# First attention: the products with the values in one piece of 512 query columns, behind both pairs of scores

**Profiler page.** One profiled execution on the slowest core, in us unless ns is written; L12 is line 12 of the kernel. 1 busy time (PEld: TensorE's weight loads), 2 busy tenths in 40 slices (PEclk: granted clock), 3 DMA queues, 4 the chain that ended last, 5 costly groups with the idle time before them and its releaser, 6 DMA issues.

```text
span 898.2 us, 17669 instructions
## 1 busy us (share of the span) xinstructions
PE 727.8 (81%) x7091; PEld 288.0 (32%) x7097; DVE 703.6 (78%) x1221; ACT 575.3 (64%) x1111; POOL 137.6 (15%) x290
## 2 busy tenths in 40 slices
PE   4675899899999885878575999999999999984474
PEld 4332344333433342433320122222222222323364
DVE  7568877797779545777679999999999999764556
ACT  1231677767776656666430799899999889894131
POOL 5132000000000224232310000000000000113402
PEclk9975899999999997989775799999999999998568
DMA  9490011011100000000830010101011000000001
GB/s 282 136 274 32 4 38 40 3 38 38 39 4 3 3 1 1 0 1 31 216 129 13 2 29 12 39 1 38 3 38 37 3 4 3 3 1 1 1 1 47
DMA packets 25549, 35.67 MB, mean 40 GB/s; under 512 B 5705, under 2 KB 12580, under 8 KB 25124
## 3 DMA queue, kind: packets, MB, share of 16 engines
q1 hardware_dynamic: 25468, 34.55, 13.8%
HBM read 20.52 MB, written 14.02 MB: 38 GB/s over the span
## 4 chain that ended last, share of the span: by engine, by line
DVE 52%; PE 29%; ACT 7%; POOL 6%; issue 4%; DMA 1%; SPq 0%; POOLq 0%; ACTq 0%; another core or an unknown queue 0%; DVEq 0%
DVE nmax L1027 24%; DVE nmax_far L1027 19%; PE ps L1381 6%; PE ps L1353 4%; PE ps L1328 3%; ACT probs L774 3%; PE ps L1298 2%; POOL rstd L531 1%; PE ps L1405 1%; PE ps L1362 1%; DVE bn L924 1%; PE ps L1592 1%; DMA OS<-masks_in 1%; PE ps L1625 1%; PE ps L1452 1%
## 5 line engine op out<-in xcount | busy, mean ns | idle before, releaser
L774 ACT ACTIVATE probs<-ps 128x512 f32<-128x512 f32 (+1 forms) x832 | 437.7, 579 | 146.3 <-PE ps L1353 85.1
L1027 DVE TENSOR_REDUCE nmax<-ps 128x2 f32<-128x1024 f32 (+3 forms) x256 | 283.6, 1119 | 38.7 <-PE ps L1334 21.8
L1381 PE MATMUL ps<-probs,Vx 128*9 128x256 f32 x3328 | 249.5, 375 | 5.5 <-ACT OS L763 3.8
L1027 DVE TENSOR_REDUCE nmax_far<-ps 128x2 f32<-128x1024 f32 (+2 forms) x192 | 207.5, 1081 | 1.2 <-PE ps L1328 1.2
L1328 PE MATMUL ps<-TK,TQ 48*128 48x512 bf16 (+3 forms) x896 | 169.9, 384 | 45.3 <-DVE nmax L1027 24.3
L1353 PE MATMUL ps<-TQ,TK 51*128 51x512 bf16 (+3 forms) x896 | 161.4, 368 | 8.0 <-ACT probs L774 3.8
L1353 PEld LDWEIGHTS ps<-TQ,TK 51*128 51x128 bf16 x896 | 41.3, 93 | 162.8 <-ACT probs L774 144.5
L1381 PEld LDWEIGHTS ps<-probs,Vx 128*9 128x9 f32 x3328 | 51.4, 88 | 124.3 <-issue 65.0
L573 POOL TENSOR_TENSOR nmax<-nmax,zeros 128x16 bf16<-128x16 f32 x32 | 7.0, 220 | 494.6 <-DVE nmax L1033 427.2
L1328 PEld LDWEIGHTS ps<-TK,TQ 48*128 48x128 bf16 x896 | 44.5, 95 | 99.0 <-DVE nmax L1027 46.3
L1334 PE MATMUL ps<-half_bf 64*128 64x128 bf16 x512 | 37.3, 230 | 0.0
(11 more groups left out here) (225 smaller groups left out, 782.7 us busy)
## 6 DMA issues: line engine op xcount, KB each, us to landing
stack<-arena SPq DMA_DIRECT2D x8, 768.0 KB, 3.9
TQ<-stack SPq DMA_DIRECT2D x32, 192.0 KB, 3.6
TK<-stack SPq DMA_DIRECT2D x32, 192.0 KB, 4.4
stack<-arena SPq DMA_DIRECT2D x8, 512.0 KB, 4.2
stack<-arena SPq DMA_DIRECT2D x8, 256.0 KB, 3.0
arena<-down_in SPq DMA_DIRECT2D x1, 1536.0 KB, 6.3
X<-x_in SPq DMA_DIRECT2D x2, 512.0 KB, 4.9
TMP<-rope_in SPq DMA_DIRECT2D x1, 1024.0 KB, 9.2
```

Source lines behind the costliest of these rows:

```text
L774: act.activation(probs[:, s % 2, j, 0:width], ps[:, second_bank(L, n, s, j), 0:width], ACT.Exp, scale=SCALE).then_inc(exps, 1)
L1027: dve.tensor_reduce((nmax, nmax_far)[half][:, par, qt // 4, :, col], ps[:, at:at + 2, 0:plan.keys(jj)], AX.X, ALU.max, negate=True)\
L1381: ins = pe.matmul(ps[32 * j:32 * j + VW, VALUE_BANK, q0:q1], Vx[:, n, kt, j, :], probs[:, s % 2, j, off:off + q1 - q0], start=(first and p ...
```

**Old kernel.**

| what | before |
|---|---|
| time, median of 3 | 899.7 us |
| the profiled execution's own time | 899.99 us |
| its span in the profile | 898.2 us |
| TensorE busy | 727.8 us (81%) |
| VectorE busy | 703.6 us (78%) |
| ScalarE busy | 575.3 us (64%) |
| mean granted clock of TensorE | 0.904 |

**Computes.**

```python
scores = jnp.einsum('bhqd,bhkd->bhqk', q, k) * scale
causal = jnp.tril(jnp.ones((t, t), dtype=bool))
scores = jnp.where(causal[None, None], scores, -jnp.inf)
att = jax.nn.softmax(scores, axis=-1)
y = jnp.einsum('bhqk,bhkd->bhqd', att, v)
y = y.transpose(0, 2, 1, 3).reshape(b, t, c)
return y @ Wc
```

**Change tried.**

`value_parts` says in which parts the products of a step are made. Before, a step that reaches into the first 256 query columns had two parts: columns 0 to 255, made between the two pairs of scores of the next step, and columns 256 to 511, made behind the second pair. Now, in the causal attention, every step has one part with all its pieces in full width, made behind the second pair of scores. The second attention is as it was.

```diff
     pieces = plan.steps[s][1]
     kt, off, c0 = pieces[-1]
-    if c0 >= 256:
-        return [[(kt, off, c0, 512)]]
+    if plan.causal or c0 >= 256:
+        return [[(kt, off, c0, 512) for kt, off, c0 in pieces]]
     return [[(kt, off, c0, 256)] + [(kt, off, c0, 512) for kt, off, c0 in pieces[:-1]],
             [(kt, off + 256 - c0, 256, 512)]]
```

**Outcome.** Change in run time: +1.9%.

The changed kernel takes 916.09 us, median of four runs (914.84 to 918.46), against 899.67 us before: ratio 1.0189, 95% interval [1.0164, 1.0215]. It is slower by 16.4 us. The profiled execution took 916.09 us, its span was 914.3 us. Now and then an execution of a kernel runs at a lower granted clock and takes longer (one of the four of the first experiment took 945.2 us, the others 912.6 to 914.3), and the ratios leave such executions out.

A forecast was written before the change was run, and what follows sets the result against it. Engines were taken to pace one another in the first attention's eight groups of 29.4 us. Per group -0.22 us, +0.3 and +0.1 netted +0.2, some 1.5 us over eight groups: 901 us, range 895.5 to 906.5.

The forecast's parts named there:

- no change the likeliest case: Whole kernel: time within 0.3% of before, chance 0.39, against 0.27 for faster and 0.34 for slower.
- The whole product: TensorE, first attention: one whole takes twice 0.43 us streaming plus one start of 0.12, so 0.98, against 1.10 for two parts.
- The last step of a group: First attention, no jobs: second pair waits for the first exponential until about 0.83 us; step 2.14 us instead of 1.85, +0.3.
- The step ahead of it: First attention, step before a group's last, also without jobs: given +0.1 us a group.
- the wide steps of the second query half: First attention: next row-max scores wait for VectorE anyway, so nothing was counted there.
- Two steps a group paced by TensorE: First attention, about two steps left where TensorE paces: cheaper products turn into time, -0.22 us a group.
- The risk named on the slow side: First attention: whole 0.98 us products delay row-max scores, VectorE runs dry 0.1 to 0.2 us in four steps a group; 906 us.
- The granted clock: First attention: profile read as full granted clock while the engines pace one another; no time was counted for a lower clock.

The follow-up runs named there:

- the first experiment: Against the kernel before: both 256-column halves kept, but in the first attention both placed behind the second pair of scores; 913.52 us, ratio 1.0186.

**Why the prediction was wrong.**

The prediction was 901 us (895.5 to 906.5), with no change the likeliest case. The kernel takes 916.1 us, 16.4 more than before.

A group of heads is worked through in ten steps. In each, TensorE makes the scores of two pairs of heads one behind the other, makes the scores from which VectorE takes the row maxima of the next group behind either pair, and multiplies the exponentials of the step before with the values. A gap is the stretch from one pair of scores to the next.

The main cause is that the products had filled TensorE's waiting time in both gaps of a step, and the change takes them out of one. TensorE works in its program's order. The second pair of scores waits for the bank that the step's first exponential frees, and the next row-max scores wait for the bank that VectorE frees. Before, a product part of 0.55 us stood in each gap and ran in that time. Now one gap has a wait in the product's place, and behind the second pair the whole product takes its 0.98 us on the path. In the sixth step, with one pair of row-max scores in each gap, the pairs stayed 1.08 us apart (1.09 before), TensorE was idle for 0.47 us of it, and the step grew from 2.40 to 2.82 us. Eight steps of a group grew like this, by 0.08 to 0.42 us, and the group from 29.44 to 31.39 us. The two steps whose products had one part before as well grew by 0.02 us at most.

That the place is enough, without the width, is shown by the kernel with both halves of 256 columns behind the second pair: it lost 1.86% (interval 1.55 to 2.18) where the change lost 1.89%. With whole products between the pairs the other gap had no product and the loss was 1.79%. With the exponentials of the first attention cut to 256 columns, the loss of the move shrank from 1.95 to 1.50 us a group. Of the rest, 0.48 us are the seventh and eighth steps, where the wait for VectorE's bank sets the length.

The Trainium skill says in "PSUM — Partial Sum Buffer", section "Engine vs sequencer instructions", that matmuls start and complete in program order. This case's trace agrees: for 0.47 us, until 202.50, the waiting scores held TensorE idle while products of the step before stood behind them, whose exponentials ScalarE had finished before it began the next ones at 201.84. In "Perfetto Trace Analysis", section "Matmuls", it says: "Larger matmuls are more efficient than smaller matmuls, when possible." By time held the trace agrees, 0.98 us for a whole against 2 x 0.55 for halves in separate gaps, but the kernel with the larger ones was slower.

Point by point (steps are numbered from 0, 9 is the last of a group):

- The whole product was estimated at 0.98 us from the halves. It measured 0.97 to 0.99. Right.
- The last step of a group was to lose 0.3 us because nothing but the exponential ends its first gap: 2.14 us, with the second pair at 0.83, were predicted, and it took 2.18 with the second pair at 0.87, 0.33 more than the 1.85 before. The step ahead of it was to lose 0.1: it lost 0.14. Right, and with the change in these two steps alone the group took 0.50 us more.
- In the wide steps of the second query half (4 to 7) nothing was counted, because the next row-max scores wait for VectorE anyway. This is the step that failed first. Steps 4 to 7 lost 0.17, 0.42, 0.23 and 0.26 us, 1.08 a group, more than half of all. With the change in these four alone the group took 1.00 us more, and the kernel 910.1 us against 897.2. A wait for VectorE in the order of TensorE's program was the very thing that the products covered. The wait didn't swallow the products once they stood behind it. The row that was read for it also showed less than it was taken for: its 0.46 us are the idle time of the weight load, and TensorE's matmuls stood idle for only 0.17 us there (189.63 to 189.80).
- Two steps a group paced by TensorE were to gain 0.11 us each (0.12 by the prediction's own figure for a step). Steps 1 and 2, the two that are left by its count, lost 0.29 and 0.08. It charged the new wait only where there are no jobs (the row-max scores beside a step). But with the half of 0.55 us gone, the first gap shrank by only 0.36 us in step 1 (1.65 to 1.29) and 0.35 in step 2 (1.22 to 0.87), while the products behind the second pair grew by 0.43; and in step 1 the row-max scores behind the second pair came 0.20 us later, waiting for VectorE.
- The risk named on the slow side, 906 us, gave four steps a group 0.1 to 0.2 us each (the four wide ones measured 0.17 to 0.42), and it put the loss down to the length of one piece. With two halves in a row in place of the piece the kernel lost as much, to within 0.3%, so the length of the piece isn't needed for it.
- The granted clock was taken to stay full. In the profiled execution it fell in three of six periods of the first attention, and these were 4.3 us longer in sum than the other three, of 16.0 us lost in the six. The steps cost 11.7.

What stays open: how the other 1.0 us a group of the loss with shorter exponentials divides between the two kinds of wait, and why two kernels with the change in some steps only lost 3.2 and 3.5 us more in the stage behind the attention (186.5 us before), at a mean granted clock within 0.01 of the one before, while the changed kernel, with the change in all steps, lost nothing there (186.2 us, at a clock 0.03 higher).

**What to carry to other kernels.**

Where an engine works in order and waits for two partners in each round, independent work between its waits is a filler. Before moving or merging it, read the distance between the waiting instructions, not the filler's own duration: if the distance stays when the filler goes (1.09 and 1.08 us here), the whole filler is added where it is put. Split such work so that each gap gets what it can hide, even if the split costs TensorE 0.12 us a step, as here (1.10 against 0.98). A row that shows a wait for VectorE doesn't make that step free; it shows where a filler should stand. And read the wait on the matmul's own row: the row of its weight load showed 0.46 us where TensorE's matmuls stood idle for 0.17.

**What the runs showed of the hardware.**

The granted clock fell inside a stage in which TensorE is busy for 83 to 86% of the time. In the kernel before, every window of 4 us from 96 to 308 us shows 1.00. In the changed kernel it fell to 0.50 (1.2 GHz) for some microseconds in three of six periods, each time in or right behind a window of 2 us in which TensorE was busy for only 1.18 to 1.39 us. Such a period was 1.2 to 1.5 us longer. The same steps in the other three periods kept the full clock, with windows as little busy in them (1.25 us from 167 to 169, 1.19 from 198 to 200). What tells the periods apart isn't shown. "TensorE: Matmul & The Clock Gate" of the Trainium skill says, in "Part 1: The HAM clock gate", that a clock gate lets TensorE run at 1.2 or 2.4 GHz by how busy it has been of late; the changed kernel's trace agrees.

In the profiled executions of kernels that lost less, 0.50, 1.00 and 1.64 us a group, the clock stayed at 1.00 in all six periods. Only the loss of 1.95 us came with a lower clock there, and only one execution of it was profiled. The profiled execution of the kernel with both halves behind the second pair showed 0.85 in nearly every window of 5 us from 100 to 350 us, between the two levels; why isn't shown.

A whole kernel's time isn't a clean measure of one stage: with the change in two steps of a group the first attention had lost 2.9 us by its end and the profiled execution 5.4, and the medians differ by 7.8.
